# Attention scores of a fused layer: fp32 matmuls of 32 rows in two row groups in place of a three-part bf16 split

**Trace summary.** The page is one execution under the profiler, slowest core; times in us unless marked ns, Lnnn a source line. Parts: engine busy times, 40 slices in busy tenths (PEclk is TensorE's granted clock), DMA queues, the critical chain, the costliest instruction groups (busy, mean ns, idle before and its releaser), DMA issues.

```text
span 1209.0 us, 18605 instructions
## 1 busy us (share of the span) xinstructions
PE 925.8 (77%) x5720; PEld 534.2 (44%) x5720; DVE 858.5 (71%) x2094; ACT 719.5 (60%) x1308; POOL 556.3 (46%) x556
## 2 busy tenths in 40 slices
PE   1455798988779895888779895888779895988763
PEld 1333354544445453544445453544445453544332
DVE  5223887889569974889569974889559974877824
ACT  4143768666557675666557675576557675666510
POOL 2745723573168515673168514674068614250220
PEclk9857999999989998999989998999989998999955
DMA  2105413440143213330143212440143212430000
GB/s 38 33 6 137 99 29 84 95 91 1 45 99 93 53 29 80 89 90 0 44 106 80 58 29 71 97 90 0 44 98 87 59 25 72 96 89 1 14 8 21
DMA packets 73301, 71.92 MB, mean 59 GB/s; under 512 B 44075, under 2 KB 65048, under 8 KB 73240
## 3 DMA queue, kind: packets, MB, share of 16 engines
q1 hardware_dynamic: 68344, 68.23, 23.8%
q0 software_dynamic: 4896, 3.05, 1.7%
HBM read 9.65 MB, written 4.97 MB: 12 GB/s over the span
## 4 chain that ended last, share of the span: by engine, by line
PE 26%; DVE 21%; POOL 20%; issue 19%; SPq 6%; ACT 4%; DMA 2%; DVEq 1%; POOLq 0%; ACTq 0%
DVE negmax L1074 12%; PE slot L1542 9%; POOL rows_flat L552 7%; SPq L397 6%; PE o_acc L1555 5%; PE slot L1439 4%; PE slot L1432 3%; ACT e_flat L858 3%; POOL rows_flat L563 2%; POOL qparts L606 2%; DVE qparts L1143 2%; PE slot L1426 2%; PE slot L1590 2%; DMA ks<-kparts 1%; DVE s_txt L1086 1%
## 5 line engine op out<-in xcount | busy, mean ns | idle before, releaser
L1074 DVE TENSOR_REDUCE negmax<-slot 123x1 f32<-123x861 f32 x448 | 467.2, 1048 | 204.6 <-PE slot L1542 185.9
L858 ACT ACTIVATE e_flat<-slot,negmax 123x861 f32<-123x861 f32 x448 | 437.0, 976 | 289.0 <-DVE negmax L1074 286.2
L1542 PE MATMUL slot<-ks,qs 128*123 128x512 bf16 (+1 forms) x1792 | 415.4, 361 | 141.2 <-ACT e_flat L858 125.2
L1542 PEld LDWEIGHTS slot<-ks,qs 128*123 128x123 bf16 x1792 | 224.1, 139 | 325.2 <-ACT e_flat L858 196.6
L1555 PE MATMUL o_acc<-e_flat,vs 123*32 123x349 f32 (+1 forms) x1792 | 188.8, 538 | 5.5 <-DVE vs L1102 4.8
L552 POOL DMA_INDIRECT rows_flat<-in_L_txt_tables,ids_now x153 | 158.3, 1035 | 62.7 <-issue 62.7
L631 POOL PARTITION_ALL_REDUCE edge<-edge x8 | 3.0, 377 | 225.3 <-issue 225.3
L1555 PEld LDWEIGHTS o_acc<-e_flat,vs 123*32 123x32 f32 x1792 | 47.7, 110 | 109.6 <-issue 97.0
L858 ACT ACTIVATION_READ_ACCUMULATOR e_flat<-slot,negmax 123x1 f32 x448 | 87.1, 194 | 0.0
L715 ACT ACTIVATE kparts<-rest_k 128x861 bf16<-128x861 f32 x32 | 29.4, 920 | 70.9 <-POOL rest_k L366 68.7
L1432 PE MATMUL slot<-nT,wqkv 96*128 96x349 f32 (+1 forms) x128 | 56.5, 568 | 16.4 <-ACT e_flat L858 15.4
(11 more groups left out here) (217 smaller groups left out, 1382.7 us busy)
## 6 DMA issues: line engine op xcount, KB each, us to landing
qs<-qparts SPq DMA_DIRECT2D x256, 107.6 KB
ks<-kparts SPq DMA_DIRECT2D x256, 107.6 KB
patches<-in_x SPq DMA_DIRECT2D x120, 49.0 KB
out<-o_c SPq DMA_DIRECT2D x16, 196.0 KB
rows_flat<-in_L_txt_tables,ids_now POOLq DMA_INDIRECT x153
out<-o_c SPq DMA_DIRECT2D x8, 215.2 KB
e_flat<-in_L_attn_W_qkv SPq DMA_DIRECT2D x1, 192.0 KB
h_all<-text SPq DMA_DIRECT2D x8, 19.2 KB
```

What stands on the lines that cost most here:

```text
L858: j.drain(act.activation(e[:, s % 2, h, :, :], j.tile[0:P, 0:NU].rearrange("p (t q) -> p t q", t=T), ACT.Exp, bias=negmax[:, s % 2, h:h + ...
L1074: dve.tensor_reduce(out=negmax[:, s % 2, h:h + 1], in_=j.tile[0:P, 0:NU], axis=AX.X, op=ALU.max, negate=True).then_inc(negmax_ready, 1)
L1542: ins = pe.matmul(j.tile[0:P, a:z], qs[g][:, h, r, t * P:(t + 1) * P], ks[g][:, h, r, a:z], start=(r == 0), stop=(r == 1))
```

**Old kernel.**

| | before |
|---|---|
| median of 3 runs | 1219.0 us (1216.17 to 1221.78) |
| span of the profiled execution | 1209.0 us |
| TensorE matmuls busy | 925.8 us (77%) |
| VectorE busy | 858.5 us (71%) |
| ScalarE busy | 719.5 us (60%) |
| GpSimd busy | 556.3 us (46%) |
| score matmuls (line 1542) busy | 415.4 us, 1792 instructions |
| copies of q parts onto the partitions | 256 DMAs of 107.6 KB |
| copies of k parts onto the partitions | 256 DMAs of 107.6 KB |

**Reference program.**

```python
h = _L0_tok_ref(x, ...)                       # q, k and tokens are the same 784 rows, three times
h = jnp.concatenate([h, _L0_txt_ref(x_txt, L0_txt_tables)], axis=1)
h = h + _L0_attn_ref(_layernorm(h, axis=-1), ...)
h = h + _L0_ffn_ref(_layernorm(h, axis=-1), ...)

# in _L0_attn_ref, H, D = (8, 32):
q, k, v = (to_heads(q), to_heads(k), to_heads(v))
scores = jnp.einsum('bhid,bhjd->bhij', q, k) * D ** (-0.5)
attn = jax.nn.softmax(scores, axis=-1)
out = jnp.einsum('bhij,bhid->bhjd', attn, v) * gate
```

**Patch.** Q and k are no longer split. After ScalarE has evicted a group's projection to SBUF in fp32, SyncE's DMAs copy each head's 32 rows directly: head h takes rows 0 to 63 (h even) or 64 to 127 (h odd). Its q is laid twice, in two row groups of 32, and its k once, the first 512 tokens in the first row group and the last 349 in the second. A score tile is then two fp32 matmuls with a contraction of 32 rows, one for each PSUM bank of the slot, with no accumulation. The buffers of the comparison masks (`less`), which shared the parts' memory, become their own.

```diff
-        qs = [sb(f"qs{g}", [128, HQ, 2, NU], BF16) for g in range(2)]
-        ks = [sb(f"ks{g}", [128, HQ, 2, NU], BF16) for g in range(2)]
+        qs = [sb(f"qs{g}", [128, HQ // 2, NU]) for g in range(2)]
+        ks = [sb(f"ks{g}", [128, HQ // 2, BANK]) for g in range(2)]
...
-        PLACED = 16 * 2 * len(PARTS)
+        PLACED = 16 * 2 * 2
...
-            def place_quad(g, turn):
-
-
-                for ready, side, r in ((q_top_ready, 0, 0), (k_top_ready, 1, 2), (q_mid_ready, 0, 1), (k_mid_ready, 1, 3)):
-                    sp.wait_ge(ready, turn + 1)
-                    for h in range(HQ):
-                        place(g, side, h, r)
-                sp.wait_ge(q_parts_ready, turn + 1)
-                sp.wait_ge(k_parts_ready, turn + 1)
-                for h in range(HQ):
-                    for side, r in ((0, 2), (0, 3), (1, 0), (1, 1)):
-                        place(g, side, h, r)
+            def place(body, b, g, name, h):
+
+                half = 2 * DH * (h % 2)
+                src = rest[name][DH * h:DH * h + DH, :]
+                for r, (a, z) in enumerate(pieces(NU)):
+                    rows_ = slice(half + DH * r, half + DH * r + DH)
+                    if name == "q":
+                        load(qs[g][rows_, h // 2, :], src, placed[h])
+                    else:
+                        load(ks[g][rows_, h // 2, 0:z - a], src[:, a:z], placed[h])
+
+            def place_quad(body, b, g):
+
+                for name in "qk":
+                    Job(body, f"{name}{g}", b).wait_drained(sp)
                     for h in range(HQ):
+                        place(body, b, g, name, h)
...
-                low_part(qparts, "q", q_mid_ready, q_parts_ready, 2 * b + 1)
-                low_part(kparts, "k", k_mid_ready, k_parts_ready, 2 * b + 1)
...
-            def top_part(body, b, k, g):
-
-                Job(body, f"{k}{g}", b).wait_drained(act)
-                parts, ready = {"q": (qparts, q_top_ready), "k": (kparts, k_top_ready)}[k]
-                copy(parts[:, 0, :], rest[k][:, :]).then_inc(ready, 1)
-
-            def mid_part(k, turn):
-
-                parts, rest_ready, ready = {"q": (qparts, q_rest_ready, q_mid_ready),
-                                            "k": (kparts, k_rest_ready, k_mid_ready)}[k]
-                act.wait_ge(rest_ready, turn + 1)
-                copy(parts[:, 1, :], rest[k][:, :]).then_inc(ready, 1)
...
-                for r in range(2):
-                    for a, z in pieces(NU):
-                        ins = pe.matmul(j.tile[0:P, a:z], qs[g][:, h, r, t * P:(t + 1) * P], ks[g][:, h, r, a:z],
-                                        start=(r == 0), stop=(r == 1))
+                for r, (a, z) in enumerate(pieces(NU)):
+                    top = 2 * DH * (h % 2) + DH * r
+                    ins = pe.matmul(j.tile[0:P, a:z], qs[g][top:top + DH, h // 2, t * P:(t + 1) * P],
+                                    ks[g][top:top + DH, h // 2, 0:z - a], start=True, stop=True)
                 j.fill(ins)
```

More of the change, by code:

```diff
@@ L52 @@
 STEPS = 2 * T
-PARTS = [((0, 0), (0, 2)), ((0, 1), (1, 2)), ((1, 0), (2, 0)), ((1, 1), (2, 1))]
 NEXT_JOBS = {(2, 0): ["A4"], (3, 1): ["A5"], (4, 3): ["A6"], (6, 0): ["A7"], (8, 0): ["A8"], (8, 2): ["A9"],
@@ L187, in build @@
         nT = sb("nT", [KP, NU])
-        qparts = sb("qparts", [128, 3, NU], BF16)
-        kparts = sb("kparts", [128, 3, NU], BF16)
         rest = {k: sb(f"rest_{k}", [128, NU]) for k in "qk"}
-        qs = [sb(f"qs{g}", [128, HQ, 2, NU], BF16) for g in range(2)]
-        ks = [sb(f"ks{g}", [128, HQ, 2, NU], BF16) for g in range(2)]
+        qs = [sb(f"qs{g}", [128, HQ // 2, NU]) for g in range(2)]
+        ks = [sb(f"ks{g}", [128, HQ // 2, BANK]) for g in range(2)]
         v = [sb(f"v{g}", [P, T, HQ * DH]) for g in range(2)]
@@ L221, in build @@
         w_tok = sb("w_tok", [P, T])
-        less = [(qparts, kparts)[t // 3][0:P, t % 3, :] for t in range(T - 1)] + [sb("less_last", [P, NU], BF16)[:, :]]
+        less_all = sb("less", [P, T, NU], BF16)
+        less = [less_all[:, t, :] for t in range(T)]
         above_cnt = sb("above_cnt", [P, T])
@@ L266, in build @@
         hub_ready = sem("hub_ready")
[L267 to L274, removed]
         placed = [sem(f"head{h}_placed") for h in range(HQ)]
@@ L359, in restart @@
                     self.n = 0
[L361 to L366, removed]
         def run(eng, iteration, prologue, epilogue):
@@ L449, in _ @@
             assert count == [NTW, NW], count
[L451 to L457, removed]
-            def place_quad(g, turn):
-                for ready, side, r in ((q_top_ready, 0, 0), (k_top_ready, 1, 2), (q_mid_ready, 0, 1), (k_mid_ready, 1, 3)):
-                    sp.wait_ge(ready, turn + 1)
-                    for h in range(HQ):
-                        place(g, side, h, r)
-                sp.wait_ge(q_parts_ready, turn + 1)
-                sp.wait_ge(k_parts_ready, turn + 1)
-                for h in range(HQ):
-                    for side, r in ((0, 2), (0, 3), (1, 0), (1, 1)):
-                        place(g, side, h, r)
+            def place(body, b, g, name, h):
[10 more added lines that the diff above has]
+                    Job(body, f"{name}{g}", b).wait_drained(sp)
+                    for h in range(HQ):
+                        place(body, b, g, name, h)
             def place_text(b):
@@ L487, in prologue @@
                         place_text(0)
-                        place_quad(0, 0)
+                        place_quad("prologue", 0, 0)
             def iteration(body, b, nxt, prev):
-                place_quad(1, 2 * b + 1)
+                place_quad(body, b, 1)
                 if nxt:
                     place_text(b + 1)
-                    place_quad(0, 2 * b + 2)
+                    place_quad(body, b, 0)
                     sp.wait_ge(patches_normed, b + 3)
@@ L601, in make_hub @@
                                    bf_rep[0:P, :].unsqueeze(1).to_broadcast([P, T, D]), ALU.add).then_inc(hub_ready, 1)
[L603 to L610, removed]
             def make_base(b):
@@ L658, in prologue @@
                 finish_norm("n", 0, n2, P, n_ready)
-                low_parts(0)
                 make_hub(0)
@@ L690, in iteration @@
                     make_hub(b + 1)
-                    low_part(qparts, "q", q_mid_ready, q_parts_ready, 2 * b + 2)
-                    rests(pool, "k", 2 * b + 2)
-                    low_part(kparts, "k", k_mid_ready, k_parts_ready, 2 * b + 2)
                     gather(b + 2, range(0, NS // 2))
@@ L863, in gelu_z @@
                 j.wait_filled(act)
-                act.wait_ge((q_parts_ready, k_parts_ready)[g], turn)
+                wait_placed(act, turn)
                 j.drain(copy(hz[g][:, :], j.tile[:, 0:NU]))
@@ L904, in prologue @@
                 evict_query_key("prologue", 0, "q", 0, 0)
-                top_part("prologue", 0, "q", 0)
                 evict_query_key("prologue", 0, "k", 0, 0)
-                mid_part("q", 0)
-                top_part("prologue", 0, "k", 0)
-                mid_part("k", 0)
                 evict_values("prologue", 0, 0)
@@ L935, in iteration @@
                             evict_query_key(body, b, "q", 1, 2 * b + 1)
-                        if at == (0, 3):
-                            top_part(body, b, "q", 1)
                         if at == (1, 0):
                             evict_query_key(body, b, "k", 1, 2 * b + 1)
[L940 to L944, removed]
                         if at == (6, 2):
@@ L968, in iteration @@
                                 evict_query_key(body, b, "k", 0, 2 * b + 2)
-                                top_part(body, b, "q", 0)
-                                top_part(body, b, "k", 0)
                             if at == (10, 0):
@@ L975, in iteration @@
                             if at == (10, 3):
-                                mid_part("q", 2 * b + 2)
                                 patch_norm(body, b, b + 2, range(4, 6))
@@ L980, in iteration @@
                                 patch_norm(body, b, b + 2, range(6, T))
-                            if at == (11, 1):
-                                mid_part("k", 2 * b + 2)
                             if at == (11, 2):
@@ L1135, in own_route, with compare @@
                 dve.sem_inc(own_route_ready)
-            def compare(b, tiles, quads):
+            def compare(b, tiles):
                 dve.wait_ge(own_route_ready, b + 1)
-                wait_placed(dve, quads)
                 for t in tiles:
@@ L1302, in prologue @@
                 n_center(0)
-                rests(dve, "q", 0)
-                rests(dve, "k", 0)
                 pick_ids(1)
@@ L1345, in iteration @@
                                 pick_ids(b + 2)
[L1346 to L1351, removed]
                         if at == (8, 2):
@@ L1364, in iteration @@
                             if at == (5, 2):
```

(16 more changed lines are left out.)

**Outcome.** The edit cost 8.6% of the run time.

| | before | after |
|---|---|---|
| median | 1217.6 us (1212.6 to 1221.8, 4 runs) | 1323.0 us (1315.4 to 1326.2, 4 runs) |
| span of the profiled execution | 1209.0 us | 1323.6 us |
| mean granted clock | 0.926 | 0.797 |
| TensorE matmuls busy | 925.8 us | 1162.4 us |
| VectorE / ScalarE / GpSimd busy | 858.5 / 719.5 / 556.3 us | 821.7 / 677.1 / 483.0 us |

The kernel became slower: ratio 1.0857, 95% interval 1.0811 to 1.0903. All engines but TensorE have less to do; TensorE is busy 237 us longer.

The account below looks back on a forecast made before the run. The prediction took TensorE, VectorE and ScalarE to share the limit. From 1219 us it took 25 for the split and 12 for the prologue, added 9 for the new scores, and forecast 1191 us, between 1160 and 1240.

Parts of the forecast that it names:

- the new score tile: Score tile on TensorE: the longer piece sets 0.86 us, with its start about 1.05 us, 0.1 more than before.
- TensorE's own load does not grow: Score matmuls: with two slots free, the next head, in the other row groups, overlaps too, so no load is added.
- The row groups overlap: Score tile's two pieces: assumed to overlap like the attend matmuls' column groups, 0.86 us in place of 1.45.
- The prediction's way to slower: Score tiles: row groups do not overlap, 0.5 us more per tile, about 1310 us; slower was given 0.23.
- The prologue: Before the first scores: eight k DMA issues and one landing after eviction, 8 us in place of 20, 12 saved.
- The removed split: ScalarE copies and VectorE subtractions: a third of 10.5 us per image counted, 3.5 us, 25 us in seven images.
- GpSimd's share: The split's work on GpSimd, about 8.6 us per image: mostly off the path.
- The price of the new scores: Score tiles on TensorE: 0.1 us charged on a fifth of 448 tiles, 9 us.

**Why the prediction was wrong.**

**What was measured, and its main cause.** The change made the kernel 8.6% slower, 1323.0 us against 1217.6. The main cause is TensorE's granted clock, whose mean fell from 0.926 to 0.797: in stretches such as 544 to 566 us of the changed kernel it stood at 1.2 GHz while TensorE was busy without a gap, and every matmul in them, scores or not, paid for it: the four instructions of an 861-column matmul that isn't a score took 3.24 us there and 1.71 at full clock. What brought it down is the number of rows that the score matmuls have in use. With 32 rows of zeros added to each of them, so that each reads 64 rows and computes the same, the kernel took 1162.6 us at a clock of 0.964: 160 us less than the change as made, and 4.7% less than before. (This kernel is called the padded one below.) Taking only those zero rows away again gave 1394 to 1593 us. In the kernel before, reading 32 rows in place of 128 in its bf16 score matmuls gave 1588.2 us at 0.626. So neither fp32 scores nor concurrent row groups are needed for it.

**The step that failed.** The prediction priced the new score tile at about 1.05 us against 0.93, charged that on a fifth of the tiles (9 us in all), and said that TensorE's own load does not grow, since the next head overlaps. All of this was worked out from rows at a clock of 0.96 or 1.00 and took that clock for granted, though the change cuts the rows that each score matmul uses from 128 to 32, in matmuls that are nearly half of TensorE's busy time. The change of clock was in none of the terms and in no rival. Measured, TensorE's busy time rose from 925.8 to 1162.4 us.

**What the Trainium skill says of this.** Its page "TensorE: Matmul & The Clock Gate", section "Part 1: The HAM clock gate", says that the gate follows how busy TensorE has been recently. The trace of before agrees: the clock is at 0.50 behind an idle TensorE at 604 us. The trace of after goes beyond it, with 4.00 us busy of 4.00 and the clock at 0.50. There the measurement decides: busy in the records isn't enough, and the rows in use count. The same page, section "Why this matters for your kernels", says that a single matmul of 32 rows takes as long as one of 128 and that the gain is in running tiles side by side. The durations at full clock agree: the four bf16 matmuls of a score tile took 0.95 us with 128 rows, in the kernel before, and 0.95 us with 32.

**The row groups overlap: right.** At full clock three tiles in a row took 2.83 us in the padded kernel, with the two matmuls of each tile on separate row groups, and 4.61 with both on the same rows. Over the kernel that is 147 us: 1310.0 us with them one after the other, 1162.6 side by side, both at 0.964. Consecutive heads overlap as well: in the change as made, where they lie on different row groups, three tiles in a row took 1.97 us. The prediction's way to slower (no overlap, about 1310 us) named a time near the measured 1323, but not what happened; the overlap was there.

**The prologue: right.** The first scores were to come 12 us earlier; they came at 95.81 us in place of 110.95, 15 us earlier. From eviction to first scores it took 8.2 us, where the prediction had 8; the other 3 us are because the chain now starts behind q's eviction, at 87.6 us, where it started behind k's, at 90.6.

**The removed split: mis-sized.** The prediction counted 25 us for ScalarE's copies and VectorE's subtractions, and held GpSimd's share to be mostly off the path. With the split's arithmetic put back into the padded kernel, its results used by nothing, the time rose by 94 us, to 1256.9. In its trace ScalarE waits 64.6 us in all for a subtraction late in GpSimd's queue; in the kernel before it is 68.7 us in six images, 11 us each. That this wait is most of the 94 us is read from the trace, not shown by a run of its own. The wait stood in the trace of before, whose page put 68.7 of the 70.9 us of idle time ahead of the copies of k down to that subtraction; a third of the busy times missed it.

**The price of the new scores: mis-sized.** The prediction had them cost 9 us and the prologue save 12. The kernel with the padded scores and the split's arithmetic kept took 1256.9 us against 1224.6 of before on the same chip, at about the same clock (0.92 to 0.94 and 0.91 to 0.94). It is 32 us slower, although its prologue is 15 us shorter too. So the padded scores, with the copies that lay their operands out, cost some 47 us, an estimate from this difference, and not 9. A tile alone lasts 1.12 us against 0.95, and TensorE's busy time in the scores rose from 415.4 us to 483.7 in the padded kernel, where consecutive heads don't overlap. How the 47 us divide between the tile, the smaller copies and their effect on the slots wasn't separated.

With the clock given back by padding, the kernel took 1162.6 us, inside the forecast range of 1160 to 1240 us. That is partly luck: both the gain of the removed split and the price of the new scores had been put far too low, and the two errors ran against each other.

**What to carry to other kernels.**

Cutting the contraction of a matmul costs nothing in its own duration, but it can cost the clock of all of TensorE's work: look at the granted clock in short windows beside TensorE's busy time, and where it falls with TensorE busy, try wider matmuls, if need be with rows of zeros (here 1162.6 us in place of 1323.0). When work is removed, look first at who waits for it, and at what stands ahead of it in its queue: a subtraction of 1.8 us on GpSimd, which was 46% busy, kept ScalarE waiting for 11 us in each of six images.

**What the runs showed of the hardware that was not expected.**

- With TensorE busy for 4.00 of 4.00 us the granted clock can stand at 0.50. Mean clocks of whole kernels: 0.626 with bf16 score matmuls of 32 rows one after the other, 0.662 to 0.774 with fp32 ones of 32 rows two side by side, 0.797 when consecutive heads also lie on different row groups, 0.964 with fp32 ones of 64 rows two side by side or of 128 rows one after the other.
- Rows of zeros count as rows in use: 32 of the 64 rows held zeros in q and in k, and the clock was 0.964.
- The scores' rows are not all that counts: with 64 rows the clock still fell to 0.50 in five images, during or right behind 28 fp32 matmuls of 96 rows and 64 columns, with TensorE busy for 2.00 of 2.00 us.
- Where the clock falls and rises again and again, the time is unsteady: the kernel with fp32 scores of 32 rows, all heads on the same row groups, took from 1394.0 to 1592.8 us in four runs, with its clock from 0.774 to 0.662.
